# Context products of the second cross attention beside the first layer's last sum, and another order of the row groups in causal self attention

## The chip, the cores and the metric

One Trainium2 chip (trn2), of which the kernel uses one core. The metric is the device time of one execution in microseconds, the median of several runs.

## The reference

The reference is a chain of four layers on x (2 batches of 512 rows, 128 wide), with a context of 2 x 32 rows. Each layer adds an attention part and a feed-forward part to x, each on the layer norm of x:

```
x = x + L0_xattn(norm(x), ctx)      # cross attention, 16 heads
x = x + L0_ffn(norm(x))             # causal self attention + dense part, 8 experts beside
x = x + L1_xattn(norm(x), ctx)      # cross attention, 16 heads of 8
x = x + L1_ffn(norm(x))             # 8 experts
x = x + L2_xattn(norm(x), ctx)      # 4 x (causal self attention, masked cross attention, feed-forward)
x = x + L2_ffn(norm(x))             # pooled experts
x = x + L3_xattn(ctx, norm(x))      # latent attention
x = x + L3_ffn(norm(x))             # 8 experts
```

The part at which the first step of the change stands is, written out (all in float32):

```
h   = x0 + rmsnorm(attended @ wo) ; ffn = silu(h @ w1) * (h @ w3) @ w2
x   = x + h + rmsnorm(ffn) * ff_w + rmsnorm(experts) * moe_w        # end of L0_ffn
q   = norm(x) @ Wq + bq ; k = ctx @ Wk.T + bk ; v = ctx @ Wv.T + bv # L1_xattn
x   = x + softmax(q k / sqrt(8)) v @ Wo.T + bo
```

## The kernel before, in words

The kernel is written per engine: each stage (`core.stage`) gives every engine a piece of its program and a set of semaphores, and each engine does its instructions in the order in which they stand. Stages within one `core.joined()` share a block and follow each other without a barrier; between two joined blocks all engines meet. Data are 8 tiles of 128 rows (`NT` = 8, four per batch); `ps` has 8 banks of 512 columns.

The end of the first joined block and the start of the second. `feed_forward` (L1687 on) ends with the dense part's output in `xn`. `rms_add` (L515) squares the eight tiles on VectorE (L531), takes the root on ScalarE (L523, L526), scales (L535) and adds to `x` (L538); TensorE only spins (`spin`, L365: products of a table with itself into a bank that nobody reads) between its waits. That ends the block. In the next block `norm` gives the layer norm of `x`: statistics (L397, L400), root (L441, L444), scaling on VectorE (L416) and ScalarE (L452), eight transposes on TensorE (L488) and the copies to `x_t` (L463 on ScalarE, L428 on VectorE). Then `fold_context` runs `ContextFold`: keys and values of the context (`project`, L689 and L690, 64 columns each); `spread_heads` (L700), which spreads them on VectorE to one copy per head with the head's rows kept (two instructions for the keys into `k_spread`, which is the memory of `acc`, and two for the values into `v_spread`, which is that of `junk`); `fold_keys` (L710), which multiplies them by Wq; `fold_values` (L718), sixteen pieces by Wo; and two copies of 1024 columns on VectorE, into `a` (L725) and `bb` (L730). `cross_attention` then makes its scores straight from `x_t` and `a`: on TensorE L847 (the bias of q) and L849, on VectorE first the row bias (L948) and for each tile the maximum (L955), on ScalarE the exponential (L917).

Causal self attention. `project_heads` makes queries and keys, split in a high and a low half (VectorE L1191 the low one), stacked by groups of four heads (L1120, L1121; L1144 and L1142 take them out), and the values (L1113). `self_attention` then runs 8 units (`UNITS`): unit u is batch u // 4 and four heads, each with 32 rows of the array. A unit has two parts that lie beside each other in time:
- the row maxima of a later unit, in 8 groups. Group g takes two of the four heads (`GROUP_PAIRS[g]`) and one tile of 128 queries (`GROUP_TILES[g]` = i), for which the causal mask leaves i + 1 tiles of keys. TensorE makes the products (`row_products`, L1019, (i + 1) x 128 columns for each head) and adds the mask in four blocks (`row_mask`, L1031), VectorE takes the maxima of both heads in one instruction (`row_maxima`, L1046);
- the unit's own scores (L1376, twelve pieces in a ring of three banks), exponentials (ScalarE L1502), masking of the diagonal (GpSimd L1476), and the values of the unit before (L1390, five parts), whose raw output ScalarE copies (L1482), TensorE turns (L1293) and VectorE divides (L1301, L1304).

A group's row products go into one of two pairs of banks (`row_banks`); so they wait until the maxima of the group two before are out. Within the loop a unit has four quarters. With u the unit whose scores are made, quarter 0 makes groups 2 and 3 of unit u + 1, quarter 1 groups 4 and 5, quarter 2 groups 6 and 7, and quarter 3 groups 0 and 1 of unit u + 2; between those two stands `turn_maxima` (L1354, L1356), which joins the maxima of unit u + 1 to its queries and so waits for its group 7. The value parts follow the first group of a quarter or the second: 256 columns after group 1, 256 after group 2, 384 after group 3, 128 after group 4, 256 after group 5; the raw turn stands after group 7. Groups 2, 4, 6 and 1 take the first pair of heads, and 3, 5, 7 and 0 the second, so that the score piece beside them lies in other rows of the array. The eight groups of unit 0 are made in `project_heads`, between the stack products 6 to 13; there VectorE takes the maxima of group 0 before the low half of the last product, on which TensorE waits ahead of group 1. Unit 0 has spins (L365) in place of the values. Unit 6 makes groups 2 to 7 only, unit 7 none.

Causal self attention occurs five times: once in the first layer (there without the rotation by position, and from 74 us on), four times in the third.

Of the kernel before, what the change touches and what calls it, by code (L numbers as in the profile page):

```python
# [15 lines left out]
P = 128  # L16
# [5 lines left out]
H = 16  # L22
# [492 lines left out]
def rms_add(core, v, weight, base, dst, eps=1e-5, spin_bank=SPIN_BANK):  # L515


    nc = core.nc
    with core.stage("rms_add", 5) as (block, (means_ready, logs_ready, rstd_ready, scaled, added, *_)):
        @block.scalar  # L520
        def _(act):
            act.wait_ge(*means_ready.at(NT))
            nc.scalar.activation(core.root[:, :], core.mean_var[:, :, 1], ACT.Ln, bias=core.eps_col(eps),  # L523
                                 scale=1.0 / P).then_inc(*logs_ready.up(1))
            act.wait_ge(*logs_ready.at(1))
            nc.scalar.activation(core.rstd[:, :], core.root[:, :], ACT.Exp, scale=-0.5).then_inc(*rstd_ready.up(1))  # L526

        @block.vector
        def _(dve):
            for n in range(NT):  # L530
                nc.vector.scalar_tensor_tensor(core.junk[:, n, :], v[:, n, :], 1.0, v[:, n, :], ALU.mult, ALU.mult,  # L531
                                               accum_out=core.mean_var[:, n, 1:2]).then_inc(*means_ready.up(1))
            dve.wait_ge(*rstd_ready.at(1))
            for n in range(NT):
                nc.vector.scalar_tensor_tensor(v[:, n, :], v[:, n, :], core.rstd[:, n:n + 1], weight, ALU.mult,  # L535
                                               ALU.mult).then_inc(*scaled.up(1))
            dve.wait_ge(*scaled.at(NT))
            nc.vector.tensor_tensor(dst, base, v, ALU.add).then_inc(*added.up(1))  # L538
            dve.wait_ge(*added.at(1))

        @block.tensor
        def _(pe):
            spin(core, 4, core.ps[:, spin_bank, :])
            for n in (NTB, NT):
                pe.wait_ge(*means_ready.at(n))
                spin(core, 4, core.ps[:, spin_bank, :])
            pe.wait_ge(*rstd_ready.at(1))
            for n in (NTB, NT):
                pe.wait_ge(*scaled.at(n))
                spin(core, 4, core.ps[:, spin_bank, :])  # L550
# [123 lines left out]
class ContextFold:  # L674
# [5 lines left out]
    def __init__(self, core, ctx_t, wk, wv, wq, wo, bk=None, bv=None):  # L680
        self.core, self.ctx_t, self.wk, self.wv, self.wq, self.wo, self.bk, self.bv = core, ctx_t, wk, wv, wq, wo, bk, bv

# [3 lines left out]
    def project(self, pe):  # L686

        nc, ps = self.core.nc, self.core.ps
        nc.tensor.matmul(ps[:, 1, 0:B * CK], self.wk, self.ctx_t, start=True, stop=True)  # L689
        nc.tensor.matmul(ps[:, 1, B * CK:2 * B * CK], self.wv, self.ctx_t, start=True, stop=True).then_inc(*self.kv_ready.up(1))  # L690

    def spread_heads(self, dve, which=(0, 1)):

        core = self.core
        dve.wait_ge(*self.kv_ready.at(1))
        parts = ((0, core.k_spread, core.consts["head_rows_scaled"], self.bk),
                 (B * CK, core.v_spread, core.consts["head_rows"], self.bv))
        for first, dst, mask, bias in (parts[i] for i in which):
            for b in range(B):
                core.nc.vector.scalar_tensor_tensor(  # L700
                    dst[:, b, :].rearrange("p (h k) -> p h k", k=CK),
                    core.ps[:, 1, first + b * CK:first + (b + 1) * CK].unsqueeze(1).to_broadcast([P, H, CK]),
                    bias if bias is not None else core.consts["zero"],
                    mask.unsqueeze(2).to_broadcast([P, H, CK]), ALU.add, ALU.mult).then_inc(*self.spread.up(1))

    def fold_keys(self, pe):
        core = self.core
        pe.wait_ge(*self.spread.at(B))
        for b in range(B):
            last = core.nc.tensor.matmul(core.ps[:, 2 + b, :], self.wq, core.k_spread[:, b, :], start=True, stop=True)  # L710
        last.then_inc(*self.product.up(1))

    def fold_values(self, pe):
        core = self.core
        pe.wait_ge(*self.spread.at(2 * B))
        for b in range(B):
            for c in range(NC):
                last = core.nc.tensor.matmul(core.ps[:, b, c * P:(c + 1) * P], core.v_spread[:, b, c * P:(c + 1) * P],  # L718
# [3 lines left out]
    def evacuate_keys(self, dve):  # L722
        core = self.core
        dve.wait_ge(*self.product.at(1))
        core.nc.vector.tensor_copy(core.a[:, :, :], core.ps[:, 2:4, :]).then_inc(*self.evacuated.up(1))  # L725

    def evacuate_values(self, dve):
        core = self.core
        dve.wait_ge(*self.product.at(2))
        core.nc.vector.tensor_copy(core.bb[:, :, :], core.ps[:, 0:2, :]).then_inc(*self.evacuated.up(1))  # L730


def fold_context(core, fold):

    with core.stage("fold_context", 4) as (block, (kv_ready, spread, product, evacuated, *_)):
        fold.signals(kv_ready, spread, product, evacuated)

        @block.tensor
        def _(pe):
            fold.project(pe)  # L740
            fold.fold_keys(pe)
            fold.fold_values(pe)
            pe.wait_ge(*evacuated.at(2))

        @block.vector
        def _(dve):
            fold.spread_heads(dve)
            fold.evacuate_keys(dve)
            fold.evacuate_values(dve)
# [254 lines left out]
GROUP_TILES = (0, 3, 0, 3, 1, 2, 2, 1)  # L1004
# [1764 lines left out]
def build(nc, ins, out):  # L2769

    with ExitStack() as ctx:
# [15 lines left out]
        with core.joined():  # L2787
# [14 lines left out]
            rms_add(core, xn, w["ff_w"], x, x, spin_bank=0)  # L2802
# [235 lines left out]
```

## Time and profile before

| | us |
|---|---|
| median of 3 runs | 1413.26 (1413.07 to 1415.92) |
| profiled execution, its time | 1413.63 |
| its span, first to last instruction | 1410.4 |
| TensorE busy | 1288.6 (91%) |
| VectorE busy | 898.1 (64%) |
| ScalarE busy | 719.5 (51%) |
| GpSimd busy | 174.1 (12%) |
| mean granted TensorE clock | 0.980 |

The page's times are those of one execution. A row of the timeline gives start, length, engine, line, operation, the tile that is written and those that are read, shapes and count; runs of the same instruction are drawn together, so that the length is that of the whole run. In brackets stands the idle time of the engine before the row and what ended it. Matmuls overlap each other, so the distance from start to start tells what one costs, and its length less. PEclk is the share of 2.4 GHz that was granted.

### The profile page before, as it was taken

The numbers are of one execution on the slowest core, as the hardware profiler recorded it, in microseconds if no ns is written. First come the engines' busy times: TensorE is split into PE (matmuls) and PEld (weight loads), VectorE is DVE, ScalarE is ACT, GpSimd is POOL, SyncE is SP. The second block draws the span as 40 slices with busy tenths as digits, with TensorE's granted clock in tenths as the row PEclk, the third lists the DMA queues.
The fourth block names the chain that finished last, engine by engine and source line by source line (L and its number), as shares of the span: only waits on it lengthen the run. The fifth ranks groups of instructions, "written<-read, shape, count | busy, mean of one in ns | idle before, by whom it ended". The sixth has DMA issues, their size and how long they took to land. (4 is left out here: it accounts for less than half of the span.)

```text
span 1410.4 us, 27148 instructions
## 1 busy us (share of the span) xinstructions
PE 1288.6 (91%) x10823; PEld 800.0 (57%) x10823; DVE 898.1 (64%) x2232; ACT 719.5 (51%) x1572; POOL 174.1 (12%) x223
## 2 busy tenths in 40 slices
PE   5799898899899989998999899988889999998998
PEld 4445464556545455555554554555447777775776
DVE  4668475654578657866587657864655777774343
ACT  2468443222258655875478547854334666663111
POOL 1213110200003220322022202320000000000000
PEclk9999899999999999999999999999997999999999
DMA  3200000200000000000000000001103000000000
GB/s 122 81 11 3 1 1 1 90 22 0 1 24 3 1 21 23 3 2 19 3 25 2 1 21 24 3 0 62 48 1 122 1 1 1 1 1 1 1 1 16
DMA packets 5452, 26.98 MB, mean 19 GB/s; under 512 B 656, under 2 KB 3024, under 8 KB 4560
## 3 DMA queue, kind: packets, MB, share of 16 engines
q1 hardware_dynamic: 5328, 25.26, 5.0%
q8 instruction: 86, 1.41, 0.4%
q14 instruction: 38, 0.31, 0.1%
HBM read 24.73 MB, written 0.52 MB: 18 GB/s over the span
## 5 line engine op out<-in xcount | busy, mean ns | idle before, releaser
L1046 DVE TENSOR_REDUCE minus_max<-ps 128x2 f16<-128x256 f32 (+2 forms) x320 | 256.5, 828 | 59.4 <-PE ps L1031 56.5
L1502 ACT ACTIVATE scratch<-ps 128x512 f32<-128x512 f32 (+1 forms) x480 | 232.2, 535 | 59.6 <-PE ps L1376 52.1
L1476 POOL TENSOR_SCALAR_AFFINE_SELECT scratch<-scratch 128x512 f32<-128x512 f32 x160 | 100.7, 642 | 552.2 <-ACT scratch L1502 552.2
L1761 PEld LDWEIGHTS ps<-weights,hidden 128*128 128x128 f32 x1088 | 127.0, 192 | 16.7 <-issue 16.7
L1390 PE MATMUL ps<-scratch,stacks 128*32 128x256 f32 (+2 forms) x1600 | 126.9, 397 | 5.3 <-DVE hidden L1304 5.3
L1761 PE MATMUL ps<-weights,hidden 128*128 128x128 f32 x1088 | 127.1, 275 | 0.0
L1376 PE MATMUL ps<-stacks 32*128 32x512 f16 (+3 forms) x640 | 125.9, 304 | 0.0
L1019 PE MATMUL ps<-stacks 32*128 32x512 f16 (+3 forms) x640 | 99.7, 304 | 8.2 <-DVE scratch L1191 4.1
L1840 DVE TENSOR_TENSOR hidden<-hidden,ps 128x512 f32<-128x512 f32 x72 | 49.3, 687 | 79.4 <-ACT hidden L1807 79.1
L1031 PE MATMUL ps<-row_masks 32*128 32x128 bf16 (+3 forms) x2560 | 99.2, 194 | 0.0
L1031 PEld LDWEIGHTS ps<-row_masks 32*128 32x128 bf16 x2560 | 91.4, 93 | 13.2
L1807 ACT ACTIVATE hidden<-ps 128x512 f32<-128x512 f32 x72 | 42.8, 596 | 99.3 <-PE ps L1739 99.3
L1019 PEld LDWEIGHTS ps<-stacks 32*128 32x128 f16 x640 | 31.4, 91 | 100.8 <-issue 44.7
L1738 PE MATMUL ps<-x_t,weights 128*128 128x512 f32 x160 | 83.6, 605 | 4.0 <-DVE hidden L1840 4.0
L1739 PE MATMUL ps<-x_t,weights 128*128 128x512 f32 x160 | 82.6, 598 | 0.0
L996 POOL TENSOR_TENSOR scratch<-scratch,row_rsum 128x512 f32<-128x512 f32 x48 | 50.3, 1048 | 166.2 <-DVE row_rsum L973 166.2
L1869 DVE SCALAR_TENSOR_TENSOR x<-ps,comb,x 128x128 f32<-128x128 f32 x128 | 36.0, 344 | 52.4 <-PE ps L1761 52.4
L2364 PE MATMUL ps<-x_t,scratch 128*128 128x512 f32 x128 | 68.8, 622 | 0.0
L2381 PE MATMUL ps<-scratch 128*128 128x128 f32 x512 | 67.5, 275 | 0.0
L365 PE MATMUL ps<-pick 128*128 128x512 f16 x194 | 56.9, 387 | 11.5 <-PEq L111 4.7
L871 PE MATMUL ps<-hidden,scratch 128*128 128x128 f32 x384 | 53.8, 283 | 14.4 <-ACT scratch L928 14.3
L1820 ACT ACTIVATE hidden<-ps,weights 128x512 f32<-128x512 f32 x34 | 23.4, 687 | 85.3 <-PE ps L1745 85.3
(322 smaller groups left out, 2377.9 us busy)
## 6 DMA issues: line engine op xcount, KB each, us to landing
weights<-in_l3f SPq DMA_DIRECT2D x1, 4184.0 KB, 13.5
weights<-in_l1f SPq DMA_DIRECT2D x1, 3076.0 KB, 10.5
weights<-in_l2b SPq DMA_DIRECT2D x4, 768.5 KB, 4.1
weights<-in_l2a SPq DMA_DIRECT2D x4, 707.5 KB, 4.0
weights<-in_l0f SPq DMA_DIRECT2D x1, 2756.0 KB, 9.0
weights<-in_l3x SPq DMA_DIRECT2D x1, 2126.0 KB, 7.9
weights<-in_l0x SPq DMA_DIRECT2D x1, 2114.0 KB, 10.4
weights<-in_l2f SPq DMA_DIRECT2D x1, 1616.5 KB, 6.8
```

The costliest lines, as they stand in the source:

```text
L1019: nc.tensor.matmul(banks[:, k, 0:(i + 1) * P], core.q_stack[head_rows(j), c, b * S + i * P:b * S + (i + 1) * P], core.k_stack[head_rows(j) ...
L1031: last = nc.tensor.matmul(banks[:, k, i * P + HROWS * r:(i + 1) * P], core.row_masks[head_rows(j), 0, r, :], core.row_masks[head_rows(j), ...
L1046: return core.nc.vector.tensor_reduce(core.minus_max[:, u % 2, i, first:first + HROWS + 1:HROWS], banks[:, :, 0:(i + 1) * P], AX.X, ALU.ma ...
L1376: last = nc.tensor.matmul(ring_bank(place_of_tile(n))[:, col:col + w], core.k_stack[head_rows(j), c, b * S + kt * P:b * S + (kt + 1) * P], ...
L1390: last = nc.tensor.matmul(ps[head_rows(j), 7, lo:hi], core.v_ones[:, b * NTB + kt, HPC * c + j, :], core.head_probs[:, (u % 2) * HPC + j, ...
L1476: nc.gpsimd.affine_select(diagonal, diagonal, pattern=[[0, HPC], [1, P]], compare_op=ALU.is_ge, fill=0.0, base=0, channel_multiplier=-1).t ...
L1502: nc.scalar.activation(core.head_probs[:, (u % 2) * HPC + HEADS[k], at:at + w], ring_bank(place_of_tile(n))[:, 0:w], ACT.Exp, scale=float( ...
L1738: nc.tensor.matmul(ps[:, 2 * (n % 2), :], gate[:, e * n_chunks + c, :], half, start=True, stop=True)
L1739: nc.tensor.matmul(ps[:, 2 * (n % 2) + 1, :], up[:, e * n_chunks + c, :], half, start=True, stop=True).then_inc(*gate_ready.up(1))
L1761: last = nc.tensor.matmul(ps[:, out_bank + h % 2, i * P:(i + 1) * P], buffer[:, h % 2, c, i * P:(i + 1) * P], down[:, e * n_chunks + c, :] ...
L2364: nc.tensor.matmul(ps[:, t % 2, :], core.u3[:, (t // NTB) % 2, i * P:(i + 1) * P], x_t[:, b * S:(b + 1) * S], start=True, stop=True).then_ ...
L2381: last = nc.tensor.matmul(ps[:, ACC_BANK + b, i * P:(i + 1) * P], core.probs3_t[:, t % 2, kt * P:(kt + 1) * P], core.v3[:, (t // NTB) % 2, ...
```

## The change

Two edits. First, `rms_add` can take a `ContextFold`: TensorE projects the context's keys and values ahead of its first spins, and after its waits for the squares makes the key and the value products, then leaves the stage without its waits for the root and the scaled tiles; VectorE spreads the heads between the squares and the scaling; ScalarE makes both copies after the root. The banks of the fold can be chosen (3; 4 and 5; 6 and 7 here), and it waits for the load of the weights itself. The layer norm moves into the first joined block, behind `rms_add`, with its spins in bank 0. `fold_context` and the two copies' calls on VectorE are gone from the second block, which is now the cross attention alone. The stage of `rms_add` has its own name, and so its own semaphores. Second, `GROUP_TILES` has another order; `GROUP_PAIRS` stays.

```diff
-def rms_add(core, v, weight, base, dst, eps=1e-5, spin_bank=SPIN_BANK):
+def rms_add(core, v, weight, base, dst, eps=1e-5, spin_bank=SPIN_BANK, fold=None):
...
-    with core.stage("rms_add", 5) as (block, (means_ready, logs_ready, rstd_ready, scaled, added, *_)):
+    with core.stage("rms_add_alone", 9) as (block, (means_ready, logs_ready, rstd_ready, scaled, added, kv_ready, spread, product,
+                                         evacuated, *_)):
+        if fold is not None:
+            fold.signals(kv_ready, spread, product, evacuated)
...
             nc.scalar.activation(core.rstd[:, :], core.root[:, :], ACT.Exp, scale=-0.5).then_inc(*rstd_ready.up(1))
+            if fold is not None:
+                fold.evacuate_by_scalar(act)
...
+            if fold is not None:
+                dve.wait_ge(*means_ready.at(NT))
+                fold.spread_heads(dve)
             dve.wait_ge(*rstd_ready.at(1))
...
         def _(pe):
+            if fold is not None:
+                fold.project(pe)
             spin(core, 4, core.ps[:, spin_bank, :])
             for n in (NTB, NT):
                 pe.wait_ge(*means_ready.at(n))
                 spin(core, 4, core.ps[:, spin_bank, :])
+            if fold is not None:
+                fold.fold_keys(pe)
+                fold.fold_values(pe)
+                return
             pe.wait_ge(*rstd_ready.at(1))
...
+    def evacuate_by_scalar(self, act):
+        core = self.core
+        for n, (target, bank) in enumerate(((core.a, self.keys), (core.bb, self.values))):
+            act.wait_ge(*self.product.at(n + 1))
+            core.nc.scalar.activation(target[:, :, :], core.ps[:, bank:bank + B, :], ACT.Copy).then_inc(*self.evacuated.up(1))
...
-GROUP_TILES = (0, 3, 0, 3, 1, 2, 2, 1)
+GROUP_TILES = (1, 2, 3, 2, 0, 3, 1, 0)
...
-            rms_add(core, xn, w["ff_w"], x, x, spin_bank=0)
+            fold = ContextFold(core, core.ctx_t, l1x["wk_t"], l1x["wv_t"], l1x["wq"], l1x["wo_t"], l1x["bk"], l1x["bv"],
+                               banks=(3, 4, 6), load=load_l1x)
+            rms_add(core, xn, w["ff_w"], x, x, spin_bank=0, fold=fold)
+            norm(core, x, xn, x_t, "layer", 1e-5, spin_bank=0)
...
         with core.joined():
             w = l1x
-            norm(core, x, xn, x_t, "layer", 1e-5)
-            fold_context(core, ContextFold(core, core.ctx_t, w["wk_t"], w["wv_t"], w["wq"], w["wo_t"], w["bk"], w["bv"]))
             cross_attention(core, x_t, x, "bias", rows=w["bo"], bq=w["bq"], load=Load("load_a", core, l1f, ins["l1f"]))
```

## Rows read from the trace of the kernel before

**Rows 1.** The timeline, 218 to 262 us, all engines: sum, norm, fold, first scores.
```profile
start us, us, engine line op out<-in xcount [idle before <-releaser]
...
236.63 2.19 DVE L535 SCALAR_TENSOR_TENSOR xn<-xn,rstd,weights 128x128 f32<-128x128 f32 x8 [0.61 <-ACT rstd L526]
...
238.86 1.22 DVE L538 TENSOR_TENSOR x<-x,xn 128x1024 f32<-128x1024 f32 x1
...
240.68 0.87 DVE L397 BATCH_NORM_STATS2 stats<-x 128x6 f32<-128x128 f32 x4 [0.60 <-PEq L111]
...
244.98 0.76 DVE L428 COPY x_t<-ps 128x256 f32<-128x256 f32 x2 [0.71 <-PE ps L488]
...
246.70 1.41 DVE L700 SCALAR_TENSOR_TENSOR acc<-ps,weights,consts 128x512 f32<-128x512 f32 x2 [0.96 <-PE ps L690]
248.02 1.40 DVE L700 SCALAR_TENSOR_TENSOR junk<-ps,weights,consts 128x512 f32<-128x512 f32 x2
...
248.16 3.52 PE L710 MATMUL ps<-acc,weights 128*128 128x512 f32 x4 [1.50 <-DVE acc L700]
...
251.52 1.95 PE L718 MATMUL ps<-weights,junk 128*128 128x128 f32 x16
...
255.00 1.12 PE L847 MATMUL ps<-acc,weights 128*128 128x512 f32 x2 [1.53 <-DVE hidden L730]
```

**Rows 2.** Busy time and clock by stretches of 2 us.
```profile
core 0: us, PE busy (x) PEld busy (x) DVE busy (x) ACT busy (x) POOL busy (x), PEclk, DMA share, GB/s
...
248.00:250.00 2.00, 1.84 (x2) 0.83 (x3) 1.42 (x3) 0.00 (x0) 0.00 (x0) 0.50 0.04 8
```

**Rows 3.** The timeline of ScalarE: two copies of 512 columns out of `ps`.
```profile
167.69 1.09 ACT L1586 ACTIVATE hidden<-ps 128x512 f32<-128x512 f32 x2
```

**Rows 4.** The timeline of TensorE, 443 to 452 us: one steady unit.
```profile
443.91 0.39 PE L1354 MATMUL ps<-stacks,ident_half 128*128 128x512 f16 x1
...
444.45 0.39 PE L1019 MATMUL ps<-stacks 32*128 32x512 f16 x2
...
445.49 0.23 PE L1019 MATMUL ps<-stacks 32*128 32x128 f16 x2
...
445.81 0.64 PE L1390 MATMUL ps<-scratch,stacks 128*32 128x256 f32 x8
446.38 0.39 PE L1019 MATMUL ps<-stacks 32*128 32x512 f16 x2
...
447.63 0.28 PE L1019 MATMUL ps<-stacks 32*128 32x256 f16 x2
...
448.34 0.34 PE L1019 MATMUL ps<-stacks 32*128 32x384 f16 x2
...
449.32 0.34 PE L1019 MATMUL ps<-stacks 32*128 32x384 f16 x2
...
449.93 0.28 PE L1019 MATMUL ps<-stacks 32*128 32x256 f16 x2
...
450.40 0.66 PE L1293 MATMUL ps<-consts,hidden 128*128 128x128 f32 x4
451.02 0.23 PE L1019 MATMUL ps<-stacks 32*128 32x128 f16 x2
...
451.52 0.39 PE L1354 MATMUL ps<-stacks,ident_half 128*128 128x512 f16 x1
```

**Rows 5.** The timeline of VectorE in the same unit: groups 3 to 7.
```profile
446.98 4.49 DVE L1046 TENSOR_REDUCE minus_max<-ps 128x2 f16<-128x1024 f32 x5 [0.36 <-PE ps L1031]
```

**Rows 6.** VectorE's groups by line and shape, 443.9 to 451.5 us.
```profile
line engine op names shapes xcount | busy us, mean ns | idle before us <-releasers
L1046 DVE TENSOR_REDUCE minus_max<-ps 128x2 f16<-128x1024 f32 x2 | 2.5, 1231 | 0.7 <-PE ps L1031 0.7
L1046 DVE TENSOR_REDUCE minus_max<-ps 128x2 f16<-128x768 f32 x2 | 1.9, 964 | 0.1
L1046 DVE TENSOR_REDUCE minus_max<-ps 128x2 f16<-128x512 f32 x2 | 1.4, 692 | 0.0
L1046 DVE TENSOR_REDUCE minus_max<-ps 128x2 f16<-128x256 f32 x2 | 0.8, 420 | 0.0
```

**Rows 7.** The timeline, 400 to 413 us: group 0 and group 1 in the projection.
```profile
401.01 0.43 DVE L1046 TENSOR_REDUCE minus_max<-ps 128x2 f16<-128x256 f32 x1 [0.86 <-PE ps L1031]
...
402.09 0.39 PE L1019 MATMUL ps<-stacks 32*128 32x512 f16 x2 [0.58 <-DVE scratch L1191]
```

More of the change, by code:

```diff
@@ L674, with __init__ @@
 class ContextFold:
-    def __init__(self, core, ctx_t, wk, wv, wq, wo, bk=None, bv=None):
+    def __init__(self, core, ctx_t, wk, wv, wq, wo, bk=None, bv=None, banks=(1, 2, 0), load=None):
         self.core, self.ctx_t, self.wk, self.wv, self.wq, self.wo, self.bk, self.bv = core, ctx_t, wk, wv, wq, wo, bk, bv
+        (self.first, self.keys, self.values), self.load = banks, load
     def signals(self, kv_ready, spread, product, evacuated):
@@ L688, in project @@
         nc, ps = self.core.nc, self.core.ps
-        nc.tensor.matmul(ps[:, 1, 0:B * CK], self.wk, self.ctx_t, start=True, stop=True)
-        nc.tensor.matmul(ps[:, 1, B * CK:2 * B * CK], self.wv, self.ctx_t, start=True, stop=True).then_inc(*self.kv_ready.up(1))
+        if self.load is not None:
+            self.load.here(pe)
+        nc.tensor.matmul(ps[:, self.first, 0:B * CK], self.wk, self.ctx_t, start=True, stop=True)
+        nc.tensor.matmul(ps[:, self.first, B * CK:2 * B * CK], self.wv, self.ctx_t, start=True,
+                         stop=True).then_inc(*self.kv_ready.up(1))
     def spread_heads(self, dve, which=(0, 1)):
         core = self.core
+        if self.load is not None:
+            self.load.here(dve)
         dve.wait_ge(*self.kv_ready.at(1))
@@ L701, in spread_heads @@
                     dst[:, b, :].rearrange("p (h k) -> p h k", k=CK),
-                    core.ps[:, 1, first + b * CK:first + (b + 1) * CK].unsqueeze(1).to_broadcast([P, H, CK]),
+                    core.ps[:, self.first, first + b * CK:first + (b + 1) * CK].unsqueeze(1).to_broadcast([P, H, CK]),
                     bias if bias is not None else core.consts["zero"],
@@ L709, in fold_keys @@
         for b in range(B):
-            last = core.nc.tensor.matmul(core.ps[:, 2 + b, :], self.wq, core.k_spread[:, b, :], start=True, stop=True)
+            last = core.nc.tensor.matmul(core.ps[:, self.keys + b, :], self.wq, core.k_spread[:, b, :], start=True, stop=True)
         last.then_inc(*self.product.up(1))
@@ L717, in fold_values @@
             for c in range(NC):
-                last = core.nc.tensor.matmul(core.ps[:, b, c * P:(c + 1) * P], core.v_spread[:, b, c * P:(c + 1) * P],
+                last = core.nc.tensor.matmul(core.ps[:, self.values + b, c * P:(c + 1) * P], core.v_spread[:, b, c * P:(c + 1) * P],
                                              self.wo, start=True, stop=True)
@@ L724, in evacuate_keys @@
         dve.wait_ge(*self.product.at(1))
-        core.nc.vector.tensor_copy(core.a[:, :, :], core.ps[:, 2:4, :]).then_inc(*self.evacuated.up(1))
+        core.nc.vector.tensor_copy(core.a[:, :, :], core.ps[:, self.keys:self.keys + B, :]).then_inc(*self.evacuated.up(1))
     def evacuate_values(self, dve):
@@ L729, in evacuate_values @@
         dve.wait_ge(*self.product.at(2))
[L730 to L749, printed above, removed]
+        core.nc.vector.tensor_copy(core.bb[:, :, :], core.ps[:, self.values:self.values + B, :]).then_inc(*self.evacuated.up(1))
+    def evacuate_by_scalar(self, act):
[3 more added lines that the diff above has]
+            core.nc.scalar.activation(target[:, :, :], core.ps[:, bank:bank + B, :], ACT.Copy).then_inc(*self.evacuated.up(1))
 class WideKeysAndValues:
```

## The prediction

> **What bounds the kernel now.** I read the page's share table first: TensorE is busy nine tenths of the span, and no other engine reaches two thirds. But that share is a mean over some thirty stages, so I went to the two places that the change touches, in the timeline.
>
> The first is the stretch between the dense half of the first feed-forward and the first layer's second cross attention [rows 1]. It is a pure chain. VectorE squares the eight tiles and waits 0.61 us for the root; it scales (2.19), adds (1.22), a new block begins (0.60 idle), the layer norm runs from 240.68 to 245.74, and then the context fold stands alone: two small products, four VectorE spreads from 246.70 to 249.42, the key products (3.52), the value products (1.95), two copies, and only at 255.00 the first score product of the cross attention, 1.53 us after TensorE's last work. While the fold runs nothing else does. Its key products also run at half the clock [rows 2]: four records in 3.52 us, 0.86 apart, where the same kind of product of the cross attention that follows stands 0.43 apart (1.12 us for two records).
>
> The second is the unit of causal self attention, which runs eight times in each of five attentions. One steady unit lasts 451.52 - 443.91 = 7.61 us [rows 4]. VectorE's row maxima and TensorE's row products share two pairs of banks, so a group's product waits for the maxima of the group two before it. In the steady unit TensorE does work nearly without a hole. VectorE is close behind: its last five reductions run back to back in 4.49 us [rows 5].
>
> **Part 1: the fold beside the last sum, the norm in the earlier block.** Counted from the end of the squares, 236.63 - 0.61 = 236.02 [rows 1].
> - Added to VectorE ahead of the scaling: the four spreads. They took 249.42 - 246.70 = 2.72, and a wait of about 0.15 for the last square stands before them. The root's 0.61 wait disappears under them, so the scaling begins near 238.9 instead of 236.63: +2.25.
> - Scaling 2.19 and sum 1.22 stay: sum done at about 242.35. The norm follows in the same block. I take 0.15 for its own wait in place of 0.60: first statistics at 242.5, against 240.68. The norm's 245.74 - 240.68 = 5.06 stays: x_t done at 247.55.
> - The block boundary comes now, 0.60, and the first score product at 248.15 to 248.2. Before: 255.00. **Gain 6.8 us.**
> - TensorE: two small products go ahead of the spins that are there anyway; key products wait for the second spread (237.6) and take 4 x 0.43 = 1.7; value products 1.95, done near 241.4. The norm's own transposes are needed only past 245, so this costs nothing. Cover: the scaling and the sum, 3.4 us, and the norm.
> - ScalarE takes both copies. Two copies of 512 columns took 1.09 [rows 3], so one of 1024 is near 1.1: done by 242.6. ScalarE is next wanted for the norm's root near 243.7, so 1.1 us is left over. Without that cover the norm would wait by the excess. The first layer's load has landed long before (it is asked for in the attention), so the new waits on it cost nothing.
> - The row bias of the cross attention (1.22 on VectorE) now starts with the block, under 2 us of score products: nothing.
>
> Bounds of part 1: the end of a boundary may cost 0.3 more or less, the wait ahead of the spreads 0 to 0.25, and a half clock in the fold would add 1.7 + 1.9 to TensorE, which still ends before 245.3. So 6.2 to 7.2 without a clock loss.
>
> **Part 2: the order of tiles.** No instruction is added. The groups now bring 2, 3, 4, 3, 1, 4, 2, 1 tiles in place of 1, 4, 1, 4, 2, 3, 3, 2; the reductions take 1.23, 0.96, 0.69 and 0.42 for 4, 3, 2 and 1 [rows 6], the same sum. What can change is who waits.
> From the starts in [rows 4] I take a slot of TensorE (row products, score product and mask together): one tile 0.32, two 0.35, three 0.41, four 0.46; value products 0.57 (256 columns), 0.79, 0.36; the turn of the raw output 0.62; the joining of the maxima 0.54. From the start of a group's products to its reduction: 0.60 for four tiles, 0.56 for three, 0.50 for two, 0.43 for one. (The four-tile one is 446.38 to 446.98 in [rows 4, 5]; 3, 2 and 1 are scaled down by the difference of the widths.) A reduction lets go of its pair 0.07 after its end.
> - Old unit, from group 2 at 445.49: group 6 at 3.83, group 7 at 4.44 where its slot was free at 4.24 (stall 0.20, for the three-tile maxima of group 5), raw turn at 4.91 against 4.79 (0.11, for ScalarE's copy), joining at 6.03 against 5.83 (0.20, for the maxima of group 7). Stalls 0.51, work 7.10.
> - New unit: group 3 at 0.46 + 0.57 = 1.03, group 4 at 1.03 + 0.41 + 0.79 = 2.23, group 5 at 2.23 + 0.32 + 0.36 = 2.91, group 6 at 2.91 + 0.46 + 0.57 = 3.94, free again at 4.30. Group 5 has four tiles: reduction from 3.51 to 4.74, so group 7 starts at 4.81: a stall of 0.51. Then 0.30, raw turn 5.11, group 0 at 5.73, joining at 6.08; group 7's one tile was reduced by 5.7, so that stall is gone, as is ScalarE's. Group 1 at 6.62, values 7.03, next group 2 at 7.60.
> So both late waits of the old order go and one of the same size comes for them: 7.60 against 7.61. I take -0.01 a unit over 5 steady units x 5 attentions = 25: -0.25. The seventh unit, which has no groups at its end, gets to its joining 0.06 sooner: 5 x 0.06 = -0.3.
> - The head of each attention goes the other way. Group 0 has two tiles instead of one: its reduction, 0.27 longer, stands on VectorE ahead of the low half of the last product, on which TensorE waits, and with it group 1 and the values' projection [rows 7]. Then group 7 waits for group 5's four tiles. Carried to the first score product I get +0.24 in four attentions and +0.07 in the first: +1.0.
> Sum of part 2: +0.5. Bounds for a unit: -0.05 to +0.07, from reading each slot and latency 0.03 off; so -1.7 to +2.5 in all, and +0.5 is the walk itself.
>
> **Sum.** -6.8 + 0.5 = -6.3. The profiled execution took 1413.63, of which 1410.4 is its span, so it would give 1407.3; it lies 0.4 over the median of the three runs, 1413.26, and from that I forecast **1407.0 us** (-0.45%). What this kernel's measurement can tell from no change is about 0.2%, or 2.8 us.
>
> **Rivals.**
> - *The new order really takes waits away (12%).* In favour: joining waits for a short last group now, and the 0.20 and 0.11 go. Against: the stall ahead of group 7. It decides if group 5's reduction starts early enough, or if the projected rows need its pair later than I think. Then 25 x 0.31 = 7.8 less at best, half of it more likely: 1403, down to 1399.5.
> - *The clock falls at the new seam (12%).* In favour: TensorE pauses 1.3 us or so between the norm's transposes and the scores, with 0.60 of boundary in it; ahead of today's key products it had been idle for 1.50, and they ran at half the clock [rows 1, 2]. Against: spins and the fold's products come before. A stretch at 1.2 GHz as long as that of today's key products, 3.5, costs half its length, 1.7, and one more such stretch elsewhere as much again: 1408.7 to 1410.4. The Trainium skill, TensorE: Matmul & The Clock Gate (Part 1: The HAM clock gate), says that the throttled state is the default and that sustained activity releases it. By that rule the moved products, which now stand between spins, run at 2.4 GHz and the scores behind the pause are at risk. The trace agrees so far as the fold of today goes: granted clock 0.50 over 248 to 250 [rows 2].
> - *The units get longer (6%), the case on the other side.* Place: the stall of 0.51 ahead of group 7 in each steady unit. If the waits at the joining and at the raw turn do not go in exchange, because VectorE's longer group 0 and 1 (0.69 and 0.96 for 0.42 and 1.23) come later still, each unit gains 0.51: 25 x 0.51 = 12.8, giving 1419.8. It equals the gain of part 1 from 0.25 a unit, and makes the kernel measurably slower from 0.37.
> - *The fold is not hidden (6%).* The spreads cost 2.25 already; if ScalarE's copies or the boundary hold the norm back by 2 to 3 us more, the gain is 4: 1409.5 to 1410.5.
>
> **How the numbers follow.** The forecast as walked, 1404.5 to 1409.5, has 64%. The range that leaves out no more than 2 in 10 reaches half into the first rival and over most of the second and fourth: 1403.2 to 1410.4. Faster by over 0.2% (under 1410.4): 0.64 + 0.12 + 0.11 + 0.04 and a little of the third, 0.91. Slower by over 0.2%: 0.03, half of the third. The same: 0.06.
>
> **What would show it.** In the changed kernel's timeline: VectorE's four spreads directly after the eighth square, scaling starting 2.9 us after it; ScalarE's two copies of 1024 columns ended before the norm's root; the first score product 12.1 to 12.3 us after the last square, where it was 19.0; no product of 0.86 spacing in between. In a steady unit: joining to joining 7.6, reductions of 1024 columns as groups 2 and 5, a pause of half a microsecond ahead of group 7's products and none ahead of the joining. From group 0 of the projection to the first score product: 0.24 longer. I would be wrong if the unit is shorter or longer than 7.55 to 7.68, since 25 of them weigh more than any other term that I am unsure of, or if a slow stretch of the clock stands where the cross attention begins.

## The result and the profile after

The changed kernel took 1403.24 us (median of 4 runs, 1402.16 to 1408.06), the kernel before 1414.59 in the same comparison (4 runs, 1413.07 to 1417.06): ratio 0.9931, 95% interval 0.9911 to 0.9951. Forecast: 1407.0, range 1403.2 to 1410.4. So the median lies 0.04 us inside the low end of the range. Measured twice more, further on, the changed kernel gave ratios of 0.9953 and 0.9942, 1406.6 and 1405.1 us from the 1413.26 that the forecast started at, well inside. Over its 19 runs its mean is 1405.5, over 81 runs of the kernel before 1413.4: 7.9 us less, with a standard error of 0.6, where the forecast had 6.3 less. One run of a later kernel, that with early spreads, took 1528.72 us at a clock of 0.837; it is in that kernel's median and in nothing else.

The profiled execution of the changed kernel is its longest, 1408.06, with a span of 1406.3. From part 5 of its page, the groups that answer to the reductions and the row products:

```profile
L1054 DVE TENSOR_REDUCE minus_max<-ps 128x2 f16<-128x512 f32 (+2 forms) x320 | 254.2, 827 | 55.6 <-PE ps L1039 51.5
L1027 PE MATMUL ps<-stacks 32*128 32x256 f16 (+3 forms) x640 | 99.8, 305 | 18.0 <-DVE minus_max L1054 12.2
```

TensorE still waits for the row maxima, 12.2 us in all: the order of tiles moved that wait. On the page of the kernel before TensorE idles 8.2 us ahead of the row products, here 18.0; ahead of the joining (L1354 before, L1362 now) the traces count 4.7 us before and 0.4 now.

The seam, from its timeline (start, duration, engine, line, operation; in brackets the idle time before it and what ended it). It answers to [rows 1].

```profile
237.96 0.28 DVE L537 SCALAR_TENSOR_TENSOR junk<-xn 128x128 f32<-128x128 f32 x1
...
238.28 1.41 DVE L721 SCALAR_TENSOR_TENSOR acc<-ps,weights,consts 128x512 f32<-128x512 f32 x2
...
239.61 1.40 DVE L721 SCALAR_TENSOR_TENSOR junk<-ps,weights,consts 128x512 f32<-128x512 f32 x2
...
239.75 1.98 PE L731 MATMUL ps<-acc,weights 128*128 128x512 f32 x4 [0.39 <-DVE acc L721]
...
240.93 2.18 DVE L544 SCALAR_TENSOR_TENSOR xn<-xn,rstd,weights 128x128 f32<-128x128 f32 x8
...
241.57 1.95 PE L739 MATMUL ps<-weights,junk 128*128 128x128 f32 x16
...
241.77 1.02 ACT L757 ACTIVATE hidden<-ps 128x1024 f32<-128x1024 f32 x1 [2.94 <-PE ps L731]
243.14 1.22 DVE L547 TENSOR_TENSOR x<-x,xn 128x1024 f32<-128x1024 f32 x1
...
243.56 1.02 ACT L757 ACTIVATE hidden<-ps 128x1024 f32<-128x1024 f32 x1 [0.76 <-PE ps L739]
244.59 0.87 DVE L397 BATCH_NORM_STATS2 stats<-x 128x6 f32<-128x128 f32 x4 [0.23 <-DVE x L547]
...
245.80 2.07 PE L365 MATMUL ps<-pick 128*128 128x512 f16 x8 [1.42 <-DVE mean_var L400]
...
247.71 1.31 PE L488 MATMUL ps<-consts,xn 128*128 128x128 f32 x8
...
248.88 0.76 DVE L428 COPY x_t<-ps 128x256 f32<-128x256 f32 x2 [0.70 <-PE ps L488]
...
250.55 1.09 PE L855 MATMUL ps<-acc,weights 128*128 128x512 f32 x2 [1.53 <-PEq L111]
```

The last square ends at 238.24 and the first score product starts at 250.55: 12.31 us, against 255.00 - 236.02 = 18.98 [rows 1]. The spreads follow the squares at once, the scaling follows the spreads, the key products end within the scaling, and ScalarE is done with its second copy at 244.58, 1.2 us before the norm's root (245.78). The key products run at full clock, as the windows of the same kernel say, beside 0.50 for the fold before [rows 2]:

```profile
240.00:242.00 2.00, 2.00 (x8) 1.04 (x8) 2.00 (x7) 0.23 (x1) 0.00 (x0) 1.00 0.00 0
248.00:250.00 2.00, 1.02 (x7) 0.54 (x5) 0.94 (x3) 1.24 (x3) 0.00 (x0) 1.00 0.00 0
```

One steady unit of causal self attention, from TensorE's timeline; it answers to [rows 4]. L1027 are the row products of a group (512 columns are four tiles, 128 one), L1362 is the joining of the maxima.

```profile
439.70 0.39 PE L1362 MATMUL ps<-stacks,ident_half 128*128 128x512 f16 x1
...
441.22 0.39 PE L1027 MATMUL ps<-stacks 32*128 32x512 f16 x2
...
442.25 0.34 PE L1027 MATMUL ps<-stacks 32*128 32x384 f16 x2
...
443.44 0.23 PE L1027 MATMUL ps<-stacks 32*128 32x128 f16 x2
...
444.12 0.39 PE L1027 MATMUL ps<-stacks 32*128 32x512 f16 x2
...
445.16 0.28 PE L1027 MATMUL ps<-stacks 32*128 32x256 f16 x2
...
446.02 0.23 PE L1027 MATMUL ps<-stacks 32*128 32x128 f16 x2 [0.41 <-DVE minus_max L1054]
...
446.91 0.28 PE L1027 MATMUL ps<-stacks 32*128 32x256 f16 x2
447.27 0.39 PE L1362 MATMUL ps<-stacks,ident_half 128*128 128x512 f16 x1
```

7.57 us from joining to joining (7.61 in the unit of [rows 4], 7.62 in most), and one wait, ahead of group 7, where the walk had put it. Counted from group 2 (441.22), groups 3 to 7, 0 and the joining start at 1.03, 2.22, 2.90, 3.94, 4.80, 5.69 and 6.05; the walk said 1.03, 2.23, 2.91, 3.94, 4.81, 5.73, 6.08.

### The profile page after: what moved, and what is told of

It reads as the page before. It is cut to its first block and busy times, and to the rows that moved or that the text cites. A ratio compares the mean times of both kernels' runs of the same rounds, so it can differ in the third digit from the quotient of the medians.

```text
span 1406.3 us, 27129 instructions
## 1 busy us (share of the span) xinstructions
PE 1283.1 (91%) x10813; PEld 797.7 (57%) x10815; DVE 897.3 (64%) x2230; ACT 721.6 (51%) x1574; POOL 174.2 (12%) x223
## 5 line engine op out<-in xcount | busy, mean ns | idle before, releaser
L1054 DVE TENSOR_REDUCE minus_max<-ps 128x2 f16<-128x512 f32 (+2 forms) x320 | 254.2, 827 | 55.6 <-PE ps L1039 51.5
L1384 PE MATMUL ps<-stacks 32*128 32x512 f16 (+3 forms) x640 | 124.9, 305 | 0.0
L1027 PE MATMUL ps<-stacks 32*128 32x256 f16 (+3 forms) x640 | 99.8, 305 | 18.0 <-DVE minus_max L1054 12.2
L1027 PEld LDWEIGHTS ps<-stacks 32*128 32x128 f16 x640 | 30.7, 91 | 110.9 <-DVE minus_max L1054 50.4
L1152 ACT ACTIVATE stacks<-ps,consts 128x512 f16<-128x512 f32 x68 | 45.2, 688 | 42.3 <-PE ps L1129 42.2
```

The source lines that it names most:

```text
L1027: nc.tensor.matmul(banks[:, k, 0:(i + 1) * P], core.q_stack[head_rows(j), c, b * S + i * P:b * S + (i + 1) * P], core.k_stack[head_rows(j) ...
L1054: return core.nc.vector.tensor_reduce(core.minus_max[:, u % 2, i, first:first + HROWS + 1:HROWS], banks[:, :, 0:(i + 1) * P], AX.X, ALU.ma ...
L1384: last = nc.tensor.matmul(ring_bank(place_of_tile(n))[:, col:col + w], core.k_stack[head_rows(j), c, b * S + kt * P:b * S + (kt + 1) * P], ...
```

## The experiments

The theory: part 1 gives all of the gain, 6.7 us, by taking the fold off the chain; part 2 gives about nothing; what the first measurement shows beyond that is the clock of its few runs. The rivals: the order gives part of it; the norm's place and not the fold's is what counts; the gain is one of clock alone. Later a second question came up: why further gains at the seam do not reach the time.

All results in one table. "Ratio" is to the kernel before in the same comparison. The last three columns are means over the runs: time, granted clock, and span times clock, which is roughly what the span would be at full clock (TensorE is busy 91% of it). It is only roughly that: low clock while TensorE waits lowers the product and costs no time. The kernel before has its clock recorded for 77 of the 81 runs.

| kernel | runs | median us | ratio [95%] | mean us | clock | span x clock |
|---|---|---|---|---|---|---|
| before (all) | 81 | | | 1413.4 | 0.9796 | 1382.7 |
| changed (all) | 19 | | | 1405.5 | 0.9815 | 1377.8 |
| fold only | 6 | 1406.96 | 0.9952 [0.9935, 0.9969] | 1405.9 | 0.9808 | 1377.3 |
| order only | 12 | 1411.55 | 0.9986 [0.9976, 0.9997] | 1411.0 | 0.9817 | 1383.1 |
| changed, again | 10 | 1406.28 | 0.9953 [0.9938, 0.9968] | 1406.0 | 0.9811 | 1377.7 |
| norm moved alone | 12 | 1412.69 | 0.9997 [0.9984, 1.001] | 1412.9 | 0.9804 | 1383.2 |
| another order | 5 | 1404.65 | 0.9944 [0.9932, 0.9956] | 1404.3 | 0.9810 | 1376.0 |
| idle products in the old fold | 11 | 1411.01 | 0.9988 [0.9977, 0.9999] | 1411.1 | 0.9821 | 1384.1 |
| copies on VectorE | 11 | 1409.87 | 0.9979 [0.9963, 0.9995] | 1410.0 | 0.9782 | 1377.6 |
| early spreads | 11 | 1408.57 | 0.9962 [0.9948, 0.9975] | 1407.9 | 0.9772 | 1374.1 |
| the same with idle products | 6 | 1408.39 | 0.9958 [0.9943, 0.9974] | 1408.0 | 0.9778 | 1375.1 |
| and the other order | 6 | 1405.50 | 0.9942 [0.9926, 0.9957] | 1405.5 | 0.9787 | 1373.8 |
| changed, third time | 5 | 1405.30 | 0.9942 [0.993, 0.9954] | 1405.7 | 0.9812 | 1377.6 |
| the last but one, again | 5 | 1404.75 | 0.9944 [0.993, 0.9958] | 1404.6 | 0.9794 | 1374.0 |

### The two parts apart

The fold and norm moved, the order of tiles as before:

```diff
-GROUP_TILES = (1, 2, 3, 2, 0, 3, 1, 0)
+GROUP_TILES = (0, 3, 0, 3, 1, 2, 2, 1)
```

> The fold and the norm moved as in the change, the groups' tiles in the old order. Theory 1 (the chain at the seam, and nothing else, gives the gain of the first edit): last square to first score product 12.3 us where it was 19.0, so -6.7 us, ratio 0.9953; the steady unit stays 7.62. Rival (the measured gain of both edits, about 10 us, holds a gain of the clock that comes with the shift of everything behind the seam by 6.7 us): -8.5 to -10 us, ratio 0.9930 to 0.9940, with a higher granted clock than before in the timed runs.

The order alone, on the kernel before:

```diff
-GROUP_TILES = (0, 3, 0, 3, 1, 2, 2, 1)
+GROUP_TILES = (1, 2, 3, 2, 0, 3, 1, 0)
```

> The old kernel with the new order of the groups' tiles alone. Theory 1: joining to joining 7.57 where it was 7.62, first to last joining of an attention 0.34 shorter, five times (-1.7 us), the head of an attention 0.31 longer, four times, and some 0.1 in the first (+1.3): -0.4 us, ratio 0.9997, no measurable difference. Rival (the gain that the forecast missed, some 3.5 us, belongs to the order): -3.5 us, ratio 0.9975.

The changed kernel unaltered, beside them:

> The changed kernel once more, unaltered, beside the others. Theory 1 with a clock that differs from run to run: sum of the seam and the order, -7.1 us, ratio 0.995, with runs some microseconds apart that go with the granted clock. Rival (a steady further gain): ratio 0.993 again, and the sum of the two single edits is not reached by them.

The fold alone has the whole gain: 0.9952 beside 0.9953 for both. Its seam is 12.36 us, as in the changed kernel, and the order-only kernel's is 18.97, as before. The order alone comes out at 0.9986, between the two ratios that were expected; its interval leaves out 1. It took 2.1 us less in the mean than the kernel before beside it (1413.2), but at a clock of 0.9817 against 0.9798; span times clock is 0.5 more than before, and the changed kernel's is 0.4 more than that of the fold alone, which is the walk's +0.5 twice. So the order does not shorten the work, and what it seems to gain goes with the clock. Why the clock is higher with it is not shown, and beside the fold nothing of it is left (0.9953 for both, 0.9952 for the fold). Together the two would be 0.9938; measured was 0.9953 and 0.9942, so they do not add up to the first measurement's 0.9931 either.

### The norm alone

The layer norm goes into the earlier block, the fold stays behind the boundary as it was:

```diff
             rms_add(core, xn, w["ff_w"], x, x, spin_bank=0)
+            norm(core, x, xn, x_t, "layer", 1e-5, spin_bank=0)
...
         with core.joined():
             w = l1x
-            norm(core, x, xn, x_t, "layer", 1e-5)
```

> The old kernel with the layer norm alone moved into the first joined block; the fold still stands alone in the second, old order of tiles. Theory 1: the norm gains 0.4 at the sum (its wait 0.2 in place of 0.6), and the seam costs 0.6 to 0.9 between norm and fold where there was 0.26: 0 to +0.3 us, ratio 1.000. Rival (the place of the seam is itself worth something, the fold little): -2 us or more, ratio under 0.9985.

0.9997. From its timeline of VectorE:

```profile
241.14 1.23 DVE L538 TENSOR_TENSOR x<-x,xn 128x1024 f32<-128x1024 f32 x1
...
242.60 0.87 DVE L397 BATCH_NORM_STATS2 stats<-x 128x6 f32<-128x128 f32 x4 [0.23 <-DVE x L538]
```

The statistics wait 0.23 where they waited 0.60 [rows 1], so 0.37 is saved ahead of the norm, but the seam as a whole is 18.92 against 18.98: the boundary's cost has only moved behind the norm. What pays is the fold beside the sum.

### The fold's clock without its place

Two and six idle products are put into the old fold, ahead of its small products and behind them, so that TensorE does not pause there:

```diff
+            spin(core, 2)
...
+            spin(core, 6)
```

> The old kernel with spins on TensorE ahead of the fold's small products (2) and ahead of its key products (6); the fold still stands alone, old order of tiles. Theory 1 (1.7 of the 6.7 us at the seam were the half clock of the key products): key products 0.43 apart, fold 1.5 to 2 us shorter, granted clock higher by one low stretch, ratio 0.9987. Rival (the clock there costs nothing that the chain sees, the 6.7 are all order): ratio 1.000.

0.9988, against an expected 0.9987. The key products from its timeline, and its window:

```profile
250.48 1.98 PE L710 MATMUL ps<-acc,weights 128*128 128x512 f32 x4 [0.21 <-DVE acc L700]
```
```profile
250.00:252.00 2.00, 1.79 (x6) 0.81 (x5) 1.74 (x3) 0.00 (x0) 0.00 (x0) 1.00 0.00 0
```

They take 1.98 where they took 3.52 [rows 1], at granted 1.00 where it was 0.50 [rows 2]. The whole seam is 1.2 shorter (17.77), since the idle products take time too; 1.7 was expected. So the clock was about a fifth of part 1's gain, the place the rest. The mean time fell by 2.4, more than the seam did, so that the ratio agrees so closely is in part luck.

### What hides ScalarE's copies

In the changed kernel the two copies go from ScalarE to VectorE, behind the sum:

```diff
-            if fold is not None:
-                fold.evacuate_by_scalar(act)
...
             nc.vector.tensor_tensor(dst, base, v, ALU.add).then_inc(*added.up(1))
+            if fold is not None:
+                fold.evacuate_keys(dve)
+                fold.evacuate_values(dve)
```

> The changed kernel with the fold's two copies on VectorE, behind the sum and ahead of the norm, in place of ScalarE. Theory 1 (ScalarE's copies lie wholly beside the scaling and the sum, VectorE is the chain): last square to first score product longer by 2 x 1.22 = 2.4, 14.7 us in place of 12.3; against the changed kernel +2.4 us. Rival (the norm's start is held by something else, the products or a block's seam): under +1.

0.9979, 3.6 us over the changed kernel's 1406.28 (from the comparison before this one), where 2.4 were expected. From its timeline:

```profile
246.21 1.22 DVE L747 COPY hidden<-ps 128x1024 f32<-128x1024 f32 x1
...
247.34 1.22 DVE L752 COPY hidden<-ps 128x1024 f32<-128x1024 f32 x1
248.47 0.86 DVE L397 BATCH_NORM_STATS2 stats<-x 128x6 f32<-128x128 f32 x4
...
249.67 3.59 PE L365 MATMUL ps<-pick 128*128 128x512 f16 x8 [3.37 <-DVE mean_var L400]
...
253.06 1.91 PE L488 MATMUL ps<-consts,xn 128*128 128x128 f32 x8
...
254.68 0.76 DVE L428 COPY x_t<-ps 128x256 f32<-128x256 f32 x2 [2.63 <-PE ps L488]
```

The seam is 16.23 us, 3.9 longer. The last square ends at 240.17, and from there to the norm's first statistics it is 8.30 us where the changed kernel has 6.35: the copies on VectorE cost 2.0, less than their 2.4, since the wait of 0.23 behind the sum goes under them. From the first statistics to x_t ready it is 6.97 in place of 5.05, and that is the other 1.9: TensorE now idles 3.37 us ahead of the norm, and its next sixteen products take 3.59 and 1.91 where the changed kernel's take 2.07 and 1.31. That is the rival of the clock that falls at the seam: it did not come in the changed kernel, where the pause is 1.42, and comes when the pause is 3.37. So the longer pause brought a second cost as large as the first.

### Early spreads, and the gain that is given back

In the changed kernel VectorE is idle for most of 3 us ahead of its last output copy. The context's small products now go between the two halves of the output products, and the spreads into that idle time, ahead of the squares, which are written to another tile; TensorE has no idle products in the sum:

```diff
+                if fold is not None and h == 1:
+                    fold.project(pe)
...
+                if fold is not None and h == len(halves):
+                    beside.norm.added_in(dve)
+                    fold.spread_heads(dve)
...
+            squares = core.junk if fold is None else core.z
```

> The changed kernel with the context's projection ahead of the feed-forward's last output products and the four spreads on VectorE in its idle time of 2.9 us ahead of the last output copy (the squares of the sum go to another tile, since the spread values live in theirs; no spins in the sum). Theory 1 (the spreads, 2.7 us on VectorE of which 0.6 replace the wait for the root, are on the path): scaling 0.6 after the last square in place of 2.7, last square to first score product 10.2 to 10.4 in place of 12.3; against the changed kernel -2.0 us. Rivals: the spreads don't fit ahead of the output copy and push it by what they are too long (0 to -1.5), or TensorE's missing spins let the clock fall (0).

A second kernel adds the idle products:

```diff
                 fold.fold_keys(pe)
                 fold.fold_values(pe)
+                for n in (NTB, NT):
+                    pe.wait_ge(*scaled.at(n))
+                    spin(core, 4, core.ps[:, spin_bank, :])
                 return
```

> The early spreads of the kernel before it, now with four idle products of TensorE after the first half of the scaling and four after the second, so that no pause of 3.9 us is left ahead of the norm. Theory (the pause took the clock, and the clock took the gain): the eight products of the norm that stood 0.42 apart in place of 0.27, and the idle products 0.42 apart, are back at full clock; last square to first score product 10.3 us (11.95 without the idle products, 12.30 in the changed kernel); as the squares end 0.5 us later, the span at full clock is 1.5 less than the changed kernel's and the time 1.5 less: about 1404.5, ratio to before 0.994. Rival (the low clock comes from elsewhere, or the spreads ahead of the squares hold something that later work waits for): 11.9 again and 1408, ratio 0.996.

Early spreads alone gave 0.9962, which is not below the changed kernel (0.9953 and 0.9942), where 2.0 us less was expected; from its timeline, then that of the kernel with idle products:

```profile
244.26 3.60 PE L365 MATMUL ps<-pick 128*128 128x512 f16 x8 [3.88 <-DVE mean_var L400]
...
247.65 1.91 PE L488 MATMUL ps<-consts,xn 128*128 128x128 f32 x8
...
250.71 1.10 PE L847 MATMUL ps<-acc,weights 128*128 128x512 f32 x2 [1.14 <-PEq L111]
```
```profile
243.30 2.95 PE L365 MATMUL ps<-pick 128*128 128x512 f16 x12 [1.06 <-DVE xn L538]
...
246.99 2.07 PE L365 MATMUL ps<-pick 128*128 128x512 f16 x8 [0.74 <-DVE mean_var L400]
...
248.90 1.31 PE L488 MATMUL ps<-consts,xn 128*128 128x128 f32 x8
...
251.55 1.09 PE L850 MATMUL ps<-acc,weights 128*128 128x512 f32 x2 [1.34 <-PEq L111]
```

The seams are 11.94 and 10.07 us (expected was about 10.3, and the changed kernel has 12.31). In the windows of the first the granted clock is 0.50 from 244 to 250, in those of the second 1.00:

```profile
246.00:248.00 2.00, 2.00 (x7) 0.98 (x6) 0.64 (x4) 1.07 (x3) 0.00 (x0) 0.50 0.00 0
```
```profile
246.00:248.00 2.00, 1.26 (x6) 0.31 (x4) 2.00 (x18) 0.50 (x2) 0.00 (x0) 1.00 0.00 0
```

So a pause of 3.88 cost the clock, and eight idle products in it gave the clock back: that part of the theory is shown. But the time did not follow: 0.9958, 1408.0 in the mean where 1404.5 was expected. The two last kernels ask where it went: the same with another order of tiles, and the changed kernel beside it. That order was tried alone first, on the changed kernel; it gave 0.9944 (1404.65 us, where 3.2 us less than the changed kernel was expected), by its ratio no less than the changed kernel's third measurement.

```diff
-GROUP_TILES = (1, 2, 3, 2, 0, 3, 1, 0)
+GROUP_TILES = (1, 3, 0, 3, 1, 2, 2, 0)
```

> The changed kernel with a third order of the tiles: the old one with the first and the last group exchanged (2, 4, 1, 4, 2, 3, 3 and 1 tiles). Theory 1 (the unit is TensorE's own work of 7.1 plus its late waits; the new order removed the waits at the raw turn and at the joining but put one of 0.5 ahead of group 7): here group 5 has three tiles again, so the wait ahead of group 7 is 0.2, the raw turn waits 0.1, and the joining does not wait, since group 7 has one tile: unit 7.42 to 7.45 where the changed kernel has 7.57, 25 x 0.13 = 3.2 us less than the changed kernel. Rival (the unit is bound by something that the order doesn't touch): 7.57 or 7.62, no difference from the changed kernel.

> The same with the order of tiles that has two as the first group and one as the last, with the three-tile group in the middle (the order of the earlier kernel with 1404.65). If both gains add up: 1.5 from the early spreads and 1.6 from the order, so 3.1 less than the changed kernel: about 1402.5, ratio 0.9925. Rival: only one of them shows, 1404.5, ratio 0.994.

> The changed kernel once more, beside the two others on the same chip. If the walk of 6.3 us is right and the first measurement's 9.8 to 11 was the clock of its few runs: ratio 0.995 to 0.9955. If the first measurement was right: 0.993.

> The kernel with the early spreads, their idle products and the other order once more. Over its first six runs span times granted clock was 1373.8, 4.0 less than the changed kernel's 1377.8 over 19 runs, but the mean clock was 0.9787 against 0.9815, and the time the same. If that clock was the luck of six runs: 0.981, mean time 1402, ratio 0.992. If this version has more slow stretches of its own: 0.979 again, 1405, ratio 0.994.

The order alone missed its mark: its unit is 448.10 - 440.56 = 7.54, where the walk had 7.42 to 7.45. Over the five attentions its traces give 1.0 us less than the changed kernel's. Part of why the walk fails can be read, from ScalarE's timeline and TensorE's:

```profile
446.38 0.60 ACT L1490 ACTIVATE hidden<-ps 128x512 f32<-128x512 f32 x1
```
```profile
447.03 0.66 PE L1301 MATMUL ps<-consts,hidden 128*128 128x128 f32 x4
```

The turn of the raw output (L1301) stands 4.91 us after group 2 (442.12), as in the old order (450.40 - 445.49 [rows 4]), behind ScalarE's copy (L1490). So the shorter slot of a one-tile group 7 is lost in that wait. The joining then comes 1.07 after the turn, where the changed kernel has 0.95; the trace names no wait for that, and it stays open.

The combined kernel has 1405.50 and 1404.75, no better than the changed kernel (1405.30), though its seam is 10.02 and its span times clock 3.8 less. So the gains did not add up (0.9925 was expected, 0.9942 came), and the clock of 0.9787 was not the luck of six runs: five more gave 0.9794. The changed kernel's 0.9942 falls between the two ratios that were put down for it. The loss stands 40 us behind the seam, in the next feed-forward. TensorE's timeline there, the combined kernel (last run) first, then the changed one (third run):

```profile
284.85 1.10 PE L1741 MATMUL ps<-x_t,weights 128*128 128x512 f32 x2
...
291.49 2.08 PE L1741 MATMUL ps<-x_t,weights 128*128 128x512 f32 x2 [2.96 <-DVE hidden L1845]
...
296.77 1.41 PE L1742 MATMUL ps<-x_t,weights 128*128 128x512 f32 x2
298.02 1.95 PE L1766 MATMUL ps<-weights,hidden 128*128 128x128 f32 x16
```
```profile
287.32 1.49 PE L1746 MATMUL ps<-x_t,weights 128*128 128x512 f32 x2
288.60 1.92 PE L1747 MATMUL ps<-x_t,weights 128*128 128x512 f32 x2
...
293.95 1.13 PE L1746 MATMUL ps<-x_t,weights 128*128 128x512 f32 x2 [1.26 <-DVE hidden L1848]
...
297.49 1.95 PE L1769 MATMUL ps<-weights,hidden 128*128 128x128 f32 x16
```

Both have a burst of eight products, a wait that ends 6.6 us after the burst's start whatever the burst took, and a second burst. In the changed kernel the low clock falls on the first burst, and the wait behind it (1.26 left of 2.96) absorbs the whole loss: 10.17 us to the next line's products. In the combined kernel the first burst is at full clock and the second runs at half: 13.17 us, 3.0 lost. I read the same interval in the profiled executions of all fourteen: 10.17 to 10.19 in the kernel before, in each of the three of the changed kernel, and in every other kernel but the three with early spreads and idle products, which have 13.12 to 13.17. There the seam's 2.3 and more is given back, as far as one profiled execution of each kernel tells. That the seam's timing is what sets it is argued, not shown: it follows only from that these three share it, and what decides where the low clock falls stays open. The kernel with idle products in the old fold has neither burst at half clock and takes 10.18, so the low clock on the first burst costs nothing.

Low clock also comes and goes at other places, with no edit at all. Two profiled executions of the same changed kernel, the first measurement's (span 1406.3) and the third's (1403.1):

```profile
698.00:700.00 2.00, 2.00 (x11) 2.00 (x11) 0.00 (x0) 0.00 (x0) 0.00 (x0) 0.50 0.00 0
```
```profile
698.00:700.00 2.00, 2.00 (x23) 1.41 (x22) 0.20 (x1) 0.35 (x1) 0.00 (x0) 1.00 0.00 0
```

The first has a low stretch here and one from 1001 to 1004 which the third lacks; each makes it about 1.6 us later, and together they are the whole difference of the two spans. The profiled execution of the early spreads without idle products (clock 0.977) has its low stretches where the first one (0.980) has them, and one more, from 243 to 250 at the seam. So in that execution the lower clock is the seam's. The profiled execution of the early spreads with idle products, that kernel's longest, has lost 2.7 us to the third one ahead of the seam, up to 158 us, in code that is the same in both: there its low stretches last longer.

## Why the prediction was right, and where its terms were off

- *Seam, forecast -6.8:* -6.67 in the profiled execution (18.98 to 12.31). Of its steps, the spreads directly behind the squares, scaling and sum are as said; the norm takes 5.05 (5.06). Three terms were mis-sized, and their errors cancel in part (+0.31, +0.08, -0.18): the boundary costs 0.91 where I took 0.60 (x_t ready at 249.64, first score product at 250.55), the norm's own wait is 0.23, not 0.15, and the scaling begins 2.69 after the last square, not 2.87, as the spreads wait for it only 0.04 where I took 0.15. The copies ended 1.2 us before the root, as forecast (1.1), and the experiment with both copies on VectorE shows what that cover is worth, 2.0.
- *Unit, forecast -0.01:* -0.05 (7.62 to 7.57 over the steady units), at the edge of its bounds. The walk gave each start to 0.04. The late waits went and the wait ahead of group 7 came for them, as said; it is 0.41 of idle time in the timeline where the walk, which counts from slot to slot, had 0.51.
- *Head of each attention, forecast +0.24:* the start of group 0 to the first score product went from 13.11 to 13.42, +0.31, and from the last joining of one attention to the first of the next it is +0.41. Over an attention the seven intervals between joinings give -0.31 (55.34 to 55.03), more than the steady units alone, so part 2 nets near +0.1 in each. That is +0.5 in all, as forecast, if the head of the first attention is like the others; there I had +0.07. So the sum is right by luck: the loops give -1.55 and the heads +2.05, where I had -0.55 and +1.0. The order-only kernel's span times clock, 0.5 more than before, agrees.
- *Sum, forecast -6.3:* by the traces -6.67 + 0.5 = -6.2. The time moved by 7.9 over all runs and by 11.35 in the first comparison. The term that was missing is the clock over the rest of the kernel. Span less span times clock went from 28.8 to 26.0 in the mean, 2.8 less; 1.7 of that is the fold's own half clock, in the seam already, and 1.1 is elsewhere. What brought it there is not shown, and some 0.6 of the 7.9 is left, as much as its standard error. The first four runs had 0.980 to 0.985 where 0.9815 is the mean of 19. The clock of those four runs carried the median 1.3 us below the forecast as walked (1404.5 to 1409.5) and to 0.04 from the end of the range; that it stopped inside was luck. The forecast's method, the profiled execution's seams summed against its own time, is right for the work and blind for this: the two profiled spans, 1410.4 and 1406.3, differ by 4.1 only, since low stretches stand at different places in them.
- *Rivals.* The clock at the new seam did not fall (granted 1.00 in every window there), though the pause ahead of the scores, 1.53, was as long as I had feared; it fell in two variants with pauses of 3.37 and 3.88. The length of the last pause does not settle it alone, as in the kernel before the clock was low behind a pause of 1.50 [rows 1, 2]. The Trainium skill, TensorE: Matmul & The Clock Gate (Part 1: The HAM clock gate), says that the throttled state is the default and sustained activity releases it; these rows agree with it. The order took no waits away in sum and did not lengthen the unit; the first rival's time, 1403, came with the first measurement, but not by its mechanism, as the fold alone has the whole gain. The fold was hidden whole.

## What to carry to other kernels

Work that stands alone between two norms is worth moving beside an engine's pure chain even if a part of it (here 2.1 us, from a wait of 0.61 to 2.69 between squares and scaling) lengthens that chain; moving the norm or the boundary alone only moves the cost. When a change lengthens a pause of TensorE, price the next products at half speed, or fill the gap. And a gain of 2 us at one place can be lost 40 us later, where the low clock then falls on work with no wait behind it: compare a second, fixed interval behind the change before the gain is believed.

## What was not expected of the hardware

- *The clock of one kernel differs from run to run and carries its time.* The kernel before had clocks whose mean is 0.9796 with a standard deviation of 0.0015, and times with one of 2.1 us. Span times clock has nearly the same mean in four sets of its runs (1382.6, 1382.6, 1382.9, 1382.8). Four runs were not enough for 0.3%.
- *Low clock ahead of a wait is free, behind it it costs in full.* The same feed-forward took 10.17 us with its first burst at half clock, 10.18 with none, and 13.17 with its second.
- *A block's boundary is not one price.* 0.60 ahead of a norm [rows 1], 0.91 ahead of score products in the changed kernel.
